# 128-wide attention: lookup sums on VectorE over four steps, low weight halves on GpSimd in pieces

**Profiler page.** How to read it: one execution, slowest core, us unless ns; L and a number is a source line. 1 busy time by engine, 2 the same in 40 slices (tenths; PEclk the granted TensorE clock), 3 DMA queues, 4 the chain that set the end, 5 groups by cost and what they waited for, 6 DMA issues and landing times. The chain is left out here.

```text
span 3512.6 us, 54030 instructions
## 1 busy us (share of the span) xinstructions
PE 3053.9 (87%) x17588; PEld 2180.8 (62%) x17588; DVE 2154.8 (61%) x4131; ACT 1753.1 (50%) x4717; POOL 1559.1 (44%) x1101
## 2 busy tenths in 40 slices
PE   8997999999999972565699899898996999969999
PEld 6675555555555541222477677777875777747777
DVE  4443777777777756888477677767675555542221
ACT  4333666666666645545445445354443666631111
POOL 2222555555555540111278678677786444400000
PEclk9998999999999995777899999999998899989999
DMA  2111000000000002111322322322323111030000
GB/s 85 36 60 40 7 24 12 24 12 24 12 24 12 18 37 99 45 36 39 123 91 79 119 85 84 130 72 96 109 85 98 62 49 49 26 145 36 36 24 13
DMA packets 76071, 198.16 MB, mean 56 GB/s; under 512 B 5792, under 2 KB 7328, under 8 KB 72736
## 3 DMA queue, kind: packets, MB, share of 16 engines
q1 hardware_dynamic: 75936, 196.27, 16.3%
HBM read 162.56 MB, written 33.69 MB: 56 GB/s over the span
## 5 line engine op out<-in xcount | busy, mean ns | idle before, releaser
L1629 POOL TENSOR_TENSOR sb_terms<-sb_terms 128x1040 f32<-128x1040 f32 (+2 forms) x160 | 615.9, 3849 | 257.0 <-DVE sb_terms L1712 249.5
L776 POOL TENSOR_TENSOR ma_probs<-ma_probs,ma_rsum 128x512 f32<-128x512 f32 x512 | 523.7, 1042 | 400.1 <-DVE ma_rsum L796 398.2
L790 DVE TENSOR_REDUCE ma_negmax<-ma_scores 128x1 f32<-128x512 f32 x512 | 343.0, 676 | 136.4 <-PE ma_scores L985 136.0
L886 ACT ACTIVATE ma_probs<-ma_scores,ma_negmax 128x512 f32<-128x512 f32 x512 | 360.2, 704 | 47.8 <-DVE ma_negmax L790 47.7
L1712 DVE TENSOR_SCALAR sb_terms<-sb_idx,sb_table 128x520 f32<-128x520 int32 x512 | 352.4, 758 | 45.6 <-DMA sb_idx<-in_tm_indices 45.6
L995 PE MATMUL ma_work<-ma_ident,ma_probs 128*128 128x128 f32 x2048 | 271.0, 276 | 23.1 <-POOL ma_probs L776 18.0
L995 PEld LDWEIGHTS ma_work<-ma_ident,ma_probs 128*128 128x128 f32 x2048 | 233.6, 141 | 81.7 <-ACT ma_probsT L915 39.2
L1006 PE MATMUL ma_obank<-ma_probsT,ma_v 128*64 128x512 f32 x1024 | 233.8, 598 | 1.5 <-DVE ma_oT_low L815 1.5
L1910 PE MATMUL sb_ring<-sb_xnT_high,sb_w_high 128*128 128x512 f32 x512 | 210.9, 412 | 26.9 <-DVE sb_w_low L1669 25.3
L1910 PE MATMUL sb_ring<-sb_xnT_low,sb_w_high 128*128 128x512 f32 x512 | 206.3, 403 | 0.0
L1910 PE MATMUL sb_ring<-sb_xnT_high,sb_w_low 128*128 128x512 f32 x512 | 205.8, 402 | 0.0
(11 more groups left out here) (364 smaller groups left out, 7744.9 us busy)
## 6 DMA issues: line engine op xcount, KB each, us to landing
sb_w_raw<-in_sb_packs SPq DMA_DIRECT2D x66, 768.0 KB, 4.7
sb_wv_raw<-in_sb_w_quads SPq DMA_DIRECT2D x16, 1024.0 KB, 6.9
sb_idx<-in_tm_indices SPq DMA_DIRECT2D x32, 260.0 KB, 5.2
looked_up<-sb_found SPq DMA_DIRECT2D x32, 260.0 KB, 5.0
tm_row_low<-looked_up SPq DMA_DIRECT2D x5, 1040.0 KB, 12.2
sa_x<-in_x SPq DMA_DIRECT2D x4, 1024.0 KB, 9.3
sa_xres<-in_x SPq DMA_DIRECT2D x4, 1024.0 KB, 7.6
stream<-sa_y SPq DMA_DIRECT2D x4, 1024.0 KB, 5.3
```

Source lines behind the costliest of these rows:

```text
L776: pool.tensor_tensor(probs[:, r, :], probs[:, r, :], rsum[:, r:r + 1].broadcast_to([P, D]), ALU.mult).then_inc(probs_ready, 1)
L790: dve.tensor_reduce(negmax[:, u % KEPT:u % KEPT + 1], scores[u % RING][:, :], AX.X, ALU.max, negate=True).then_inc(negmax_ready, 1)
L886: act.activation(probs[:, r, :], scores[u % RING][:, :], ACT.Exp, bias=negmax[:, r:r + 1], accum_out=sums[:, r:r + 1]).then_inc(exps_ready, 1)
L1629: pool.tensor_tensor(out, left, right, ALU.add).then_inc(sums_made, 1)
```

**Old kernel.**

- time, median of 3 runs: 3522.46 us (3519.82 to 3524.64)
- the profiled execution: 3514.29 us, span 3512.6 us
- TensorE (PE) busy in the span: 3053.9 us, 87%
- VectorE (DVE): 2154.8 us, 61%
- ScalarE (ACT): 1753.1 us, 50%
- GpSimd (POOL): 1559.1 us, 44%
- in 1822 to 1884 us, about a quad of the stage, of 62 us: TensorE 57.61, VectorE 47.25, ScalarE 30.61, GpSimd 51.99
- in 2194 to 2256 us, at the end of a group, of 62 us: TensorE 51.68, VectorE 40.81, ScalarE 21.14, GpSimd 39.68

**Reference program.**

```python
def _L1_attn_ref(x, Wqkv, bqkv, Wout, bout):
    B, S, D = (2, 512, 512); H, Dh = (16, 128)   # runs on x of 16 x 128 x 512
    qkv = (x @ Wqkv + bqkv).reshape(b, s, 3, H, Dh).transpose(2, 0, 3, 1, 4)
    q, k, v = (qkv[0], qkv[1], qkv[2])
    scores = jnp.einsum('bhqd,bhkd->bhqk', q, k) / sqrt(Dh)
    scores = jnp.where(causal, scores, NEG)
    weights = jax.nn.softmax(scores, axis=-1)
    out = jnp.einsum('bhqk,bhkd->bhqd', weights, v)
    return out.transpose(0, 2, 1, 3).reshape(b, s, H * Dh) @ Wout + bout

def _ghost_linear(x, idx, lut):                  # in _L1_ffn_ref, the last stage
    return jnp.einsum('bsh,oh->bso', x, lut[idx])

x = x + _L1_attn_ref(_layernorm(x, axis=-1), ...)
```

**Change tried.** GpSimd makes no sums any more. VectorE adds the terms itself, in a single buffer of terms, with the halves laid out over the four steps: terms of the first half and their sum in step 1 (of four), terms of the second half in step 2, their sum in step 3, and a whole slice in step 4, the one with the values, with the copy of Q before its last sums; the last slice of a group stands ahead of the output adds. GpSimd makes the low halves: a pack in three pieces of 512 columns, half a quad of value weights in two. The loads of indices and stores of results move with the sums.

```diff
-        terms = [st.sb(f"terms{i}", [P, HALF, SLICE]) for i in range(2)]
+        terms = st.sb("terms", [P, HALF, SLICE])
...
-                    if h % 2 == 1:
-                        if h > 1:
-                            store_found(s0 + (h // 2 - 1))
-                        if not (last and h == HEADS - 1):
-                            load_indices(s0 + (h // 2 + 1))
+                    if h % GB == 0 and h > 0:
+                        store_found(s0 + (h // 2 - 1))
+                    if h % GB == 1:
+                        load_indices(s0 + (h // 2 + 1))
+                    if h % GB == 2:
+                        store_found(s0 + h // 2 - 1)
+                    if h % GB == 3 and not (last and h == HEADS - 1):
+                        load_indices(s0 + (h // 2 + 1))
...
-            def add(n, count, out, left, right):
-
-                if count % 3:
-                    pool.wait_ge(sums_made, SUMS * n + (count + SUMS + 1))
-                pool.tensor_tensor(out, left, right, ALU.add).then_inc(sums_made, 1)
-
-            def halve(n, count, half, out):
-
-                t = terms[half]
-                add(n, count, t[:, 0:4, :], t[:, 0:4, :], t[:, 4:8, :])
-                add(n, count + 1, t[:, 0:2, :], t[:, 0:2, :], t[:, 2:4, :])
-                add(n, count + 2, out, t[:, 0, :], t[:, 1, :])
-
-            def lookup(n):
-                pool.wait_ge(terms_made, 2 * n + 1)
-                halve(n, 0, 0, first_half[:, :])
-                pool.wait_ge(terms_made, 2 * n + 2)
-                halve(n, 3, 1, terms[1][:, 0, :])
-                pool.wait_ge(found_stored, n * 16 + 16)
-                pool.wait_ge(sums_made, SUMS * n + 2 * SUMS)
-                pool.tensor_tensor(found[:, :], first_half[:, :], terms[1][:, 0, :], ALU.add).then_inc(sums_made, 1)
+            def low_piece(out, raw, high):
+                return pool.tensor_tensor(out, raw, high.bitcast(F32), ALU.subtract)
+
+            def low_pack(n, h):
+                pool.wait_ge(w_ready, n)
+                pool.wait_ge(w_high, n + 1)
+                for i in range(3):
+                    cols = slice(i * D, (i + 1) * D)
+                    ins = low_piece(w[h % 2][1][:, cols], w_raw[:, cols], w[h % 2][0][:, cols])
+                ins.then_inc(w_ready, 1)
+
+            def low_quad(m, half):
+                pool.wait_ge(wv_high, 2 * m + (half + 1))
+                for k in (2 * half, 2 * half + 1):
+                    ins = low_piece(wv[1][:, k, :], wv_raw[:, k, :], wv[0][:, k, :])
+                if half == 1:
+                    ins.then_inc(wv_ready, 1)
 
             def group(g, last):
-                with pool.Fori(0, HEADS // 4) as i:
-                    lookup(g * (HEADS // 2) + i)
-                if not last:
-                    rstd_step(pool, tmp, minus_half, g + 1, var_ready, rstd_ready)
-                pool.wait_ge(bc_in, 16)
-                pool.wait_ge(xres_in, g * 16 + 16)
-                for j in range(GB):
-                    ins = pool.tensor_tensor(y[:, j, :], y[:, j, :], bias_bc[:, :], ALU.add)
-                ins.then_inc(biased, 1)
-                with pool.Fori(HEADS // 4, HEADS // 2) as i:
-                    lookup(g * (HEADS // 2) + i)
+                n0 = g * HEADS
+                for h in range(1, HEADS + 1):
+                    if not (last and h == HEADS):
+                        low_pack(n0 + (h + 2), h + 2)
+                    if h % GB in (1, 2) and not (last and h // GB == QUADS - 1):
+                        low_quad(g * QUADS + (h // GB + 1), h % GB - 1)
+                    if h == 4 and not last:
+                        rstd_step(pool, tmp, minus_half, g + 1, var_ready, rstd_ready)
+                    if h == 8:
+                        pool.wait_ge(bc_in, 16)
+                        pool.wait_ge(xres_in, g * 16 + 16)
+                        for j in range(GB):
+                            ins = pool.tensor_tensor(y[:, j, :], y[:, j, :], bias_bc[:, :], ALU.add)
+                        ins.then_inc(biased, 1)
 
...
             def make_terms(n, half):
-
                 if half == 0:
                     dve.wait_ge(idx_in, n * 16 + 16)
-
-                dve.wait_ge(sums_made, SUMS * n + (SUMS + 1 if half else SUMS // 2 + 1))
+                    dve.wait_ge(sums_made, SUMS * n + 1)
+                else:
+                    dve.wait_ge(sums_made, SUMS * n + 4)
                 for j in range(HALF):
                     entry = half * HALF + j
-                    ins = dve.tensor_scalar(terms[half][:, j, :], idx[:, :], float(entry), table[:, entry:entry + 1],
+                    ins = dve.tensor_scalar(terms[:, j, :], idx[:, :], float(entry), table[:, entry:entry + 1],
                                             ALU.is_equal, ALU.mult)
                 ins.then_inc(terms_made, 1)
+
+            def add_terms(n, half):
+                out = terms[:, 0, :] if half else first_half[:, :]
+                done = 3 * half
+                dve.wait_ge(terms_made, 2 * n + (half + 1))
+                for out, left, right in ((terms[:, 0:4, :], terms[:, 0:4, :], terms[:, 4:8, :]),
+                                         (terms[:, 0:2, :], terms[:, 0:2, :], terms[:, 2:4, :]),
+                                         (out, terms[:, 0, :], terms[:, 1, :])):
+                    dve.tensor_tensor(out, left, right, ALU.add).then_inc(sums_made, 1)
+                    done += 1
+                    dve.wait_ge(sums_made, SUMS * n + (done + 1))
+                if half:
+                    dve.wait_ge(found_stored, n * 16 + 16)
+                    dve.tensor_tensor(found[:, :], first_half[:, :], terms[:, 0, :], ALU.add).then_inc(sums_made, 1)
 
...
-                n0 = g * HEADS
+                n0, s0 = g * HEADS, g * (HEADS // 2)
                 for h in range(HEADS):
-                    crowded = h % GB == 0
                     if h > 0:
+                        n = s0 + h // 2 - (h % GB != 1)
                         row_max(n0 + h, h)
                         o_low_part(n0 + (h - 1), h - 1)
                         invert_sums(n0 + h)
-                        if not crowded:
+                        if h % GB == 0:
+                            make_terms(n, 0)
+                            add_terms(n, 0)
+                            make_terms(n, 1)
+                            q_out(n0 + (h + 1), h + 1)
+                            add_terms(n, 1)
+                        else:
+                            if h % GB == 1:
+                                make_terms(n, 0)
                             if made_in(("Q", h + 1), last):
                                 q_out(n0 + (h + 1), h + 1)
-                        make_terms(g * (HEADS // 2) + h // 2, h % 2)
-                        if h == HEADS - 2 and not last:
-                            low_xnT(g + 1, range(KD // 2))
-                        low_pack(n0 + (h + 2), h + 2)
-                    if h % GB in (1, 2) and not (last and h // GB == QUADS - 1):
-                        low_quad(g * QUADS + (h // GB + 1), h % GB - 1)
-                    if crowded:
+                            if h % GB == 1:
+                                add_terms(n, 0)
+                            if h % GB == 2:
+                                make_terms(n, 1)
+                            if h == HEADS - 2 and not last:
+                                low_xnT(g + 1, range(KD // 2))
+                            if h % GB == 3:
+                                add_terms(n, 1)
+                    else:
                         q_out(n0 + (h + 1), h + 1)
                     if h == HEADS - 2 and not last:
                         low_xnT(g + 1, range(KD // 2, KD))
...
                 o_low_part(n0 + (HEADS - 1), HEADS - 1)
                 if not last:
                     invert_sums(n0 + HEADS)
-                    make_terms(g * (HEADS // 2) + HEADS // 2, 0)
-                    low_pack(n0 + (HEADS + 2), HEADS + 2)
+                n = s0 + (HEADS // 2 - 1)
+                make_terms(n, 0)
+                add_terms(n, 0)
+                make_terms(n, 1)
+                add_terms(n, 1)
                 dve.wait_ge(biased, g + 1)
```

More of the change, by code:

```diff
@@ L1580, in store_found @@
             def store_found(n):
-                sp.wait_ge(sums_made, SUMS * n + (2 * SUMS + 1))
+                sp.wait_ge(sums_made, SUMS * n + (SUMS + 1))
                 sp.dma_start(looked_up[n], found[:, :]).then_inc(found_stored, 16)
@@ L1612, in _ @@
         def _(pool):
-            pool.sem_inc(sums_made, SUMS + 1)
             pool.sem_inc(found_stored, 16)
@@ L1725, in _ @@
             dve.wait_ge(table_in, 16)
-            make_terms(0, 0)
             low_pack(2, 2)
+            dve.sem_inc(sums_made, 1)
             def group(g, last):
-                n0 = g * HEADS
+                n0, s0 = g * HEADS, g * (HEADS // 2)
                 for h in range(HEADS):
-                    crowded = h % GB == 0
                     if h > 0:
```

(1 more changed line is left out.)

**Outcome.** Run time went up by 1.5%.

The changed kernel takes 3575.01 us (median of 4 runs, 3569.48 to 3580.81) where the kernel before takes 3523.55: it is slower, ratio 1.0147 with a 95% interval of 1.0126 to 1.0169. The profiled execution took 3580.81 us, at the upper end of these, so its steps serve here to apportion the loss, not to size it.

The account below looks back on a forecast made before the run. Forecast: VectorE's queue ended last, its total staying near 45 us per four steps but spread better against TensorE's 10.8 us a step; -64 - 24 + 18 + 10 = -60 us gave 3463 us, range 3430 to 3515.

Parts of the forecast that it names:

- the term of the ordinary quads: 128-wide attention: less queueing of low halves and evener VectorE steps take 4 us off each of 16 quads, -64 us.
- their undisturbed duration: VectorE's sums: 7,800 columns a slice at 1.75 us for 1,536 columns, 8.9 us a slice, 18 us for two.
- a relief: VectorE's terms: GpSimd's sixteen short pieces replace fourteen large adds, giving some 5 us back per four steps.
- the other three terms: Outside the ordinary quads: -24 us at group ends, +18 us for whole slices there, +10 us at the stage's end.
- The next inputs' low halves: Three group ends: these low halves had waited behind weights; 8 us off each, -24 us.
- The end of the stage: After the last low half of the attended values: the whole slice ahead of the output adds costs 10 us.
- The whole slice ahead of the output adds: Three group ends: a slice of about 17 us stands there, costing some 6 us each, +18 us.
- The rival named in the prediction: GpSimd's pieces stretch VectorE's sums by half, each quad costs 2 us more, about 3555 us; slower had chance 0.13.

**Why the prediction was wrong.**

**The outcome.** I forecast 3463 us, 60 us less; the changed kernel took 3575.0 us against 3523.6 before, 1.5% more. The main cause: in the new layout VectorE's sums and GpSimd's subtractions run at the same moment, both read two operands from SBUF, and each holds the other up. With GpSimd's pieces cut from 512 to 16 columns, and VectorE's work unchanged, the kernel took 3461.1 us, 114 us less and 1.8% under the kernel before. A slice's seven additions took 9.2 us in that run (2 x 2.32 + 2 x 1.24 + 3 x 0.70), and 12.9 us in the changed kernel (2 x 2.61 + 2 x 1.87 + 1.59 + 2 x 1.20). That run also ends TensorE's waits for late low halves; with the low halves early and GpSimd's reads of 512 columns kept, 46 of the 114 us were still lost (3507.3 us), so at least these are the collisions alone.

**The step that failed** is the term of the ordinary quads: 4 us off each of 16, -64 us. In the profile they cost about +61 us, 3.8 each. I had priced the sums at their undisturbed duration (8.9 us a slice; 9.2 was right), and put their meeting with GpSimd's pieces at nothing in the sum, counting only a relief, since sixteen short pieces take the place of fourteen large additions. The relief came: terms went from 765 to 620 ns, 4.6 us for a quad where I had 5. But before, VectorE's instructions there were mostly terms; now VectorE has two-operand sums of its own, and the pieces are tied to ScalarE's high half, so that they start just when the sums do. Two slices lost 2 x 3.7 = 7.4 us to that in each quad, and the gap between forecast and profile is 7.8. The two sizes are alike, but not the same thing: with the pieces cut to 16 columns the same quads cost 39 us less than before, 2.4 each, so that 6.3 of the 7.8 us went with the pieces, and the rest is the step with the values (below).

The Trainium skill's page "SBUF — State Buffer", section "Who interferes with whom", says that a VectorE instruction with two SBUF inputs contends with a GpSimd instruction that reads SBUF, and not with one that only writes it. The same page of the Trainium skill, section "SBUF: two separate sides", adds that whichever starts first holds the shared port pair for its whole instruction. The traces agree: two subtractions of 16 columns took 2.85 us during a sum of 2,080 columns and 0.39 us in the open, and 160 fills by GpSimd left the sums at 3.59 + 0.70 us.

**Of the other three terms two held, and the third came out by luck.** The next inputs' low halves no longer wait behind weights near a group's end: that step went from 22.6 to 13.7 us three times, 27 us where I had 24. The end of the stage, from the last row maximum to the next stage's first load, went from 28.3 to 37.3 us, 9 us where I had 10. The whole slice ahead of the output adds cost 22.4 to 28.5 us at three group ends, 18 us as forecast; but with the pieces cut these ends took 25.0 us, so that the slice itself cost some 8 us and the other 10 went with the pieces. Nor does it bear the forecast out that the kernel with the pieces cut came to 3461.1 us: its quads gained 39 us where I had 64, and its group ends cost less.

**Why lost time on VectorE was lost time on the kernel.** In the quad of the changed kernel whose timeline was read, no row maximum has idle time before it. I had VectorE's queue in the first step of a quad at about 12.5 us, in steps two and three at about 9, below TensorE's 10.8, and in the step with the values at 21. Step one needs about 10.8 us of TensorE; VectorE's queue there is 11.8 us undisturbed and 14.1 us with collisions. In step three the sums of the second half and the last addition took 7.0 to 8.1 us instead of 5.0, most of these steps took 12.2 us, and no row maximum at their end waited for TensorE. In the steps with values I let a queue of 21 us pass because I took TensorE's need to be 21 us as well; before the change these steps took 18.0 to 20.2 us, and with the whole slice cut to 8 columns 18.2 in step 4 of a group and 20.4 in step 12. So the stacked slice costs some us there even with the pieces cut (20.6 us in step 4 and 21.8 in step 12), and the step takes 23.1 us with collisions. In step 8 GpSimd's output-bias adds fell on the slice too, 27.0 us; with them moved to step 10 that step was 23.0 and the kernel 3554.3 us.

**The rival named in the prediction** was this one: sums stretched by half, each quad 2 us longer than before, 3555 us. They were stretched by 40%, and a quad still cost 3.8 us more, so the rival was priced too low as well. The chance of 0.13 for slower was too small, since the trace of before had the warning in it. Eight terms took 3.28 us when GpSimd was idle, and 5.2 to 6.7 us when it wasn't. And the very operation that the sums were priced by, VectorE's subtraction of 1,536 columns, took 1.75 us nearly everywhere, but 2.8 to 5.2 us in 8 of 66 cases, as here during GpSimd's additions (2192.38 to 2200.81 us):

```profile
2193.43 5.15 DVE L1669 TENSOR_TENSOR sb_w_low<-sb_w_raw,sb_w_high 128x1536 fp32r<-128x1536 f32 x1
```

**Offloading bought nothing.** With the low halves put back on VectorE as whole packs, the sums staying there too, the kernel took 3566.9 us: GpSimd took 9.4 us off VectorE in each quad, and what the two engines cost each other took it back. The Trainium skill's page "Perfetto Trace Analysis", section "Optimizing Scalar/DVE Operations", warns that moving work between the two engines might not help; 3566.9 against 3575.0 us says the same.

**What stays open.** GpSimd's pieces, stretched from 3.7 to as much as 7.1 us, also make the low halves late, and TensorE waits for some, 38.9 us between 1760 and 2750 us. With pieces of 16 columns and the low halves made late by 160 small fills the kernel took 3545.4 us; of the 84 us above the 3461.1, where the fills were few, 53 lie in the steps with values and at the group ends, where the fills' own collisions with terms explain them, and at most 36, in steps two and three, are lateness. With low halves early and the large reads kept it took 3507.3 us, where steps one, those with values and the group ends stayed long (14.4, 23.7 and 25.6 us in the mean), while in step three the reads had slid past the sums. So the collisions are shown for steps one, four and the ends. In step two several things come together: a wait of TensorE for a late low half cost nothing where the granted clock stayed at full speed (a step of 9.7 us), and where the clock fell to half Q came late, terms of 3.28 us took 8.47 beside GpSimd's pieces, and the step took 14.0 us. How the loss there splits between collisions, lateness and clock isn't settled, since no run held the clock fixed; nor is whether other piece sizes would do better, which wasn't tried.

**What to carry to other kernels.**

Work moved between VectorE and GpSimd is priced by when the two run, not by the sum of either engine: look in the trace for the same instruction with and without the other engine beside it (here 3.3 and 5.2 to 6.7 us for eight terms before the change), and use the longer one wherever both are released by the same event. Put two-operand SBUF work of the two engines at different points of the step, and give the step that has no slack (here the one in which TensorE also projects the values) the least. A budget over four steps hides a step whose own queue is longer than TensorE's work.

**What the runs showed of the hardware.**

- The cost of such a collision is not in proportion to an instruction's length, and a short one can pay more than a long one: in step one of the quad shown 520 columns of a sum went from 0.70 to 1.64 us, by 0.94 us, and the two longer additions before it, of 2,080 and 1,040 columns, from 3.59 to 4.98 us, by 1.39 us together. One piece of GpSimd takes 1.24 us in the open (3.71 / 3).
- Fills on GpSimd, four columns each, that read nothing, don't slow VectorE's two-operand sums, but slow its terms, a one-operand operation with a table scalar: 7.27 against 3.29 us for eight. The Trainium skill's page "SBUF — State Buffer", section "Who interferes with whom", lists that operation among those that can enter a mode with both ports and then contend with GpSimd; the trace agrees, and the fills meant as harmless delay were not harmless.
- 160 such fills in a line took 5.0 us, 31 ns each, where 39 took 1.27 us: far less than the 0.1 us that the mean single fill shows in the table of groups (99 ns), so that a delay made of them is to be measured first.
